# A segment softmax on one core: the running maxima laid out head by head, and one join moved ahead of a chunk's scans

## Chip, cores and metric

The kernel runs on one core of a Trainium2 chip. The metric is device time in microseconds (us) of one execution; the time of a kernel is the median of its runs.

## What is computed

The program is a stack of four graph layers over 12,500 nodes and 212,500 edges sorted by destination. The change touches one step of the last layer, the softmax over the edges that enter a node. From the reference:

```
logits = (q[dst] * k).sum(-1) / np.sqrt(dh)
seg_max = jax.ops.segment_max(logits, dst, num_segments=n)
ex = jnp.exp(logits - seg_max[dst])
denom = jax.ops.segment_sum(ex, dst, num_segments=n)
alpha = ex / denom[dst]
```

There are 16 heads (`NH3`), so each edge has 16 logits. The step in question takes, for each edge and head, the maximum over all edges with the same destination, subtracts it and takes the exponential. The division by the sum comes in a later stage.

## The kernel before

**The stages.** `build` calls the stages one after the other: ordering the edges and planning their slots, then for each layer a pass over nodes and a pass over edges, then `softmax_3`, then `edges_3_sums` and `mix_3`. Each stage is a block of its own, and the next one starts when all engines have left the one before it. `softmax_3` waits, at its end, for its stores to land.

**Slots.** The edges lie in 1760 (`NS`) rows of 128 slots. In `softmax_3` partition p holds 1760 consecutive slots, in the order of the sorted destinations, so that almost every node's edges lie side by side in one partition, and a node that crosses from one partition to the next is stitched afterwards.

**The tiles.** `L` is `[128, 1760, 17]` f32: for each slot 16 logits and one gate value. The 16 heads are worked in four chunks (`CQ`) of four heads (`HQ`). `logits(c)` is the part of `L` for chunk c: runs of 4 neighbouring elements, each run 68 bytes after the last. `M` is `[128, 2, 7040]` f32: two buffers for maxima, used in turn by even and odd chunks. `of(c)` (line 2202) is the view of a buffer with the axes slot e and head h. Before the change the buffer is `(e h)`: slot after slot with the four heads of a slot side by side, so that the elements of one head lie 16 bytes apart. `wall` is 0 inside a node and -1e30 where a node begins. `to_left` and `to_right` are bf16 rows that lie in what was the tile of source indices (`keep_src` in the profile); they are 0 where an edge's node reaches to the left or right end of its partition and hugely negative elsewhere.

**The steps of one chunk.** All are on the vector engine (DVE) unless another one is named.

- `scans(c)`: for each of the four heads a forward scan with a running maximum (line 2296, reads `wall` and `L`, writes one head of `M`), then for each head a backward scan in place (line 2298, reads `wall` and `M`). Then two tiny copies put the maxima at both ends of each partition into `ends`. For c of 2 and above it first waits for `shifted`, that is until the subtraction of chunk c-2 has been done, as it writes over the same half of `M`.
- `cross(c)`: TensorE turns `ends` over, two scans of 128 elements carry maxima across partitions (lines 2313, 2315), and TensorE turns them back.
- `join(c)`: a tiny copy of the carries out of PSUM (line 2322), then eight operations (line 2329), two for each head: `m[:, :, h] = max(reach + carry, m[:, :, h])`, where `reach` is `to_left` or `to_right`, over 1760 elements of one head. Below they are called fixes. Each bumps the semaphore `fixed`.
- The subtraction of the maxima. For chunks 0 to 2 it is one operation of GpSimd (POOL, line 2268) over 128 x 7040 elements, `L = L - M`, once all eight fixes of the chunk are done; it bumps `shifted`. For chunk 3 it is four DVE operations of 128 x 1760 (line 2351), one for each quarter of the slots.
- The exponential, on ScalarE (ACT): chunks 0 to 2 whole (line 2229), chunk 3 by quarters (line 2232). After each quarter SyncE stores that quarter of the whole of `L` (line 2219). ACT also takes the sigmoid of the gate column of `L` (line 2226), one element every 68 bytes.

**The order.** It is written out by hand at the end of DVE's part, one line for each step (lines 2334 to 2348). Each DVE operation in a chain bumps a semaphore and DVE waits for it before the next one. POOL and ACT have simple loops over the chunks, which only wait for the semaphores named. TensorE's order is fixed as well: turn ends of 0 and 1, turn back 0 and 1, then the same for 2 and 3.

Of the kernel before, what the change touches and what calls it, by code (L numbers as in the profile page):

```python
# [321 lines left out]
def after(eng, sem, j, n=0):  # L322

    if j >= n:
        eng.wait_ge(sem, j - n + 1)
# [1849 lines left out]
def softmax_3(nc, keep, dram, ins):  # L2175
# [3 lines left out]
    HQ, CQ = 4, NH3 // 4  # L2179
    PIECES = [(k * NS // 4, (k + 1) * NS // 4) for k in range(4)]  # L2180
    with ctx:
        L = st.sb("L", [P, NS, LW])
        M = st.sb("M", [P, 2, NS * HQ])
# [16 lines left out]
            return bass.AP(tensor=flat.tensor, offset=flat.offset + off, ap=[[NS, P], [1, NS + 1]])  # L2200

        def of(c):
            return M[:, c % 2, :].rearrange("p (e h) -> p e h", h=HQ)

        def logits(c):
            return L[:, :, c * HQ:(c + 1) * HQ]

        cur, prv = M[:, 0, 0:NS + 1], M[:, 0, 2 * NS:3 * NS + 1]
        with nc.Block() as block:
# [54 lines left out]
            @block.gpsimd  # L2264
            def _(pool):
                for c in range(CQ - 1):
                    pool.wait_ge(fixed, 2 * HQ * (c + 1))
                    nc.gpsimd.tensor_tensor(logits(c), logits(c), of(c), ALU.subtract).then_inc(shifted, 1)

            @block.vector  # L2270
            def _(dve):
# [17 lines left out]
                def scans(c):  # L2289

                    scan.start(c)
                    if c >= 2:
                        dve.wait_ge(shifted, c - 1)
                    m, x = of(c), logits(c)
                    for h in range(HQ):
                        scan.link(nc.vector.tensor_tensor_scan(m[:, :, h], wall[:, 0:NS], x[:, :, h], -BIG, ALU.add, ALU.max))
                    for h in range(HQ):
                        scan.link(nc.vector.tensor_tensor_scan(m[:, ::-1, h], wall[:, 1:NS + 1][:, ::-1], m[:, ::-1, h], -BIG,
                                                               ALU.add, ALU.max))
                    scan.end()  # L2300
                    after(dve, ends_turned, c, 2)
                    nc.vector.tensor_copy(ends[:, c % 2, 0, :], m[:, NS - 1, :])
                    nc.vector.tensor_copy(ends[:, c % 2, 1, :], m[:, 0, :]).then_inc(ends_ready, 1)

                def cross(c):

                    after(dve, ends_turned, c)
                    after(dve, run_ready, c, 2)
                    nc.vector.tensor_copy(endsT[:, c % 2], ps_e[0:HQ, c % 2, 0:2 * P].rearrange("p (j e) -> p j e", j=2)
                                          ).then_inc(ends_copied, 1)  # L2310
                    after(dve, ends_copied, c)
                    after(dve, carry_turned, c, 2)
                    nc.vector.tensor_tensor_scan(run[:, c % 2, 0, 1:P + 1], stopT[:, 0, :], endsT[:, c % 2, 0, :], -BIG,
                                                 ALU.add, ALU.max)
                    nc.vector.tensor_tensor_scan(run[:, c % 2, 1, 0:P][:, ::-1], stopT[:, 1, ::-1], endsT[:, c % 2, 1, ::-1],
                                                 -BIG, ALU.add, ALU.max).then_inc(run_ready, 1)

                def join(c):

                    after(dve, carry_turned, c)  # L2320
                    after(dve, fixed, 2 * HQ * c - 1, 2 * HQ)
                    nc.vector.tensor_copy(carry[:, c % 2], ps_c[:, c % 2, 0:2 * HQ].rearrange("p (j h) -> p j h", j=2)
                                          ).then_inc(carry_ready, 1)
                    after(dve, carry_ready, c)
                    fix.start(c)
                    m = of(c)
                    for j, reach in enumerate((to_left, to_right)):
                        for h in range(HQ):
                            fix.link(nc.vector.scalar_tensor_tensor(
                                out=m[:, :, h], in0=reach, scalar=carry[:, c % 2, j, h:h + 1], in1=m[:, :, h],  # L2330
                                op0=ALU.add, op1=ALU.max))
                    fix.end()
# [6 lines left out]
                cross(0)  # L2339
                cross(1)  # L2340
                join(0)
                scans(2)
                join(1)
                scans(3)
                cross(2)
                cross(3)
# [714 lines left out]
```

## Time and profile before

| what | us |
|---|---|
| time before, median of 3 runs | 14394.39 (14384.85 to 14398.37) |
| the profiled execution's own time | 14436.45 |
| its span in the trace | 14434.5 |
| DVE busy in the span | 9402.0 (65%) |
| POOL busy | 9301.9 (64%) |
| TensorE matmuls busy | 9802.7 (68%) |
| ACT busy | 4393.3 (30%) |

The profiled execution was 42.1 us longer than the median of the runs without a profile. The shares are averages over a dozen stages with different limits, so that they say little about the one stage that the change touches; what counts there is which engine each wait of that stage ends on. Its trace names lines of the kernel and its tiles (`sm_` is the prefix of this stage), POOL is GpSimd, SPq is the queue on which SyncE issues transfers. A fix or scan shows its own busy time; if it has to wait for a port to memory once it has been issued, that time is part of its duration.

### The profile page before, as it was taken

The numbers are of one execution on the slowest core, as the hardware profiler recorded it, in microseconds if no ns is written. First come the engines' busy times: TensorE is split into PE (matmuls) and PEld (weight loads), VectorE is DVE, ScalarE is ACT, GpSimd is POOL, SyncE is SP. The second block draws the span as 40 slices with busy tenths as digits, with TensorE's granted clock in tenths as the row PEclk, the third lists the DMA queues.
The fourth block names the chain that finished last, engine by engine and source line by source line (L and its number), as shares of the span: only waits on it lengthen the run. The fifth ranks groups of instructions, "written<-read, shape, count | busy, mean of one in ns | idle before, by whom it ended". The sixth has DMA issues, their size and how long they took to land. (4 is left out here: it accounts for less than half of the span.)

```text
span 14434.5 us, 262743 instructions
## 1 busy us (share of the span) xinstructions
PE 9802.7 (68%) x50542; PEld 8201.0 (57%) x50543; DVE 9402.0 (65%) x33123; ACT 4393.3 (30%) x11434; POOL 9301.9 (64%) x8716
## 2 busy tenths in 40 slices
PE   3665666798777774444444444579999999961886
PEld 1555555545666664444444444457777777751775
DVE  4677776766555555555555555567777777777777
ACT  2111111241000001111111111356666666642663
POOL 2777777204777774888888888357777777751113
PEclk9889888997555555666666666799999999985998
DMA  5444444354333333555555555556666666652885
GB/s 184 124 128 128 128 128 128 92 200 148 106 106 104 106 106 107 70 70 70 70 70 70 69 69 70 140 132 145 144 144 143 146 145 144 144 145 88 202 202 128
DMA packets 2084144, 1747.51 MB, mean 121 GB/s; under 512 B 655255, under 2 KB 1809528, under 8 KB 2069370
## 3 DMA queue, kind: packets, MB, share of 16 engines
q0 software_dynamic: 485696, 722.14, 26.0%
q1 hardware_dynamic: 1534906, 965.68, 24.0%
q10 hardware_dynamic: 63360, 57.70, 1.4%
q8 instruction: 61, 1.00, 0.0%
q14 instruction: 121, 0.99, 0.0%
HBM read 1280.80 MB, written 525.27 MB: 125 GB/s over the span
## 5 line engine op out<-in xcount | busy, mean ns | idle before, releaser
L1465 POOL DMA_INDIRECT scratch_side<-e_sums,e_index x1760 | 2783.0, 1581 | 549.3 <-issue 470.1
L1182 POOL DMA_INDIRECT e_msg<-scratch_hw,e_gidx x1760 | 1684.2, 957 | 1322.7 <-ACT e_gidx L1220 786.7
L1960 POOL DMA_INDIRECT e_skv<-scratch_skv,e_gidx x1760 | 1755.1, 997 | 665.5 <-issue 534.6
L580 POOL DMA_INDIRECT e_kv<-scratch_kv,e_gidx x1760 | 1733.4, 985 | 689.4 <-issue 512.8
L1480 PE MATMUL e_ps_j<-e_same,e_collect 128*128 128x128 f32 x3520 | 898.3, 436 | 1802.1 <-DVE e_same L1531 1802.1
L1480 PEld LDWEIGHTS e_ps_j<-e_same,e_collect 128*128 128x128 f32 x3520 | 769.3, 322 | 1922.4 <-DVE e_same L1531 1679.7
L1997 PE MATMUL e_ps_h<-l_kvq,e_spread 128*128 x3520 | 1508.0, 509 | 130.2 <-POOL e_spread L1971 75.6
L1210 PE MATMUL e_ps_a<-e_msg,e_collect 128*128 128x128 f32 x3520 | 904.0, 438 | 658.3 <-issue 378.8
L614 PE MATMUL e_ps_a<-e_vals,e_collect 128*128 128x152 f32 x3520 | 662.1, 339 | 888.3 <-DVE e_vals L701 886.7
L1210 PEld LDWEIGHTS e_ps_a<-e_msg,e_collect 128*128 128x128 f32 x3520 | 785.2, 328 | 693.1 <-issue 424.9
L614 PEld LDWEIGHTS e_ps_a<-e_vals,e_collect 128*128 128x128 f32 x3520 | 549.1, 215 | 1002.0 <-issue 575.4
L1999 PE MATMUL e_ps_h<-e_wa,e_attr 69*128 69x257 f32 x3520 | 1052.5, 380 | 0.0
L1999 PEld LDWEIGHTS e_ps_h<-e_wa,e_attr 69*128 69x128 f32 x3520 | 669.6, 190 | 520.2 <-issue 1.3
L1548 DVE CAST e_index<-e_dest 128x4 int32<-128x4 f32 x440 | 74.8, 170 | 1361.7 <-DMA scratch_side<-e_sums,e_index 1361.2
L1503 ACT COPY e_joint<-e_ps_j 128x512 f32<-128x512 f32 x440 | 257.8, 586 | 2296.7 <-PE e_ps_j L1480 2296.7
L2018 PE MATMUL e_ps_o<-e_w,e_hT 128*128 128x128 f32 x7040 | 930.1, 275 | 0.6 <-ACT e_hT L2056 0.6
L1971 POOL TENSOR_SCALAR e_spread<-e_dlr,keep_iota_col 128x256 f32<-128x256 bf16 x880 | 851.3, 967 | 115.4 <-PE e_ps_h L1999 93.2
L2056 ACT ACTIVATE e_hT<-e_ps_t,e_cols 128x256 f32<-128x256 f32 x1760 | 904.2, 569 | 0.0
L2018 PEld LDWEIGHTS e_ps_o<-e_w,e_hT 128*128 128x128 f32 x7040 | 855.1, 192 | 1.3 <-ACT e_hT L2056 1.3
L2104 DVE TENSOR_TENSOR e_xs<-e_skv,e_ps_h 128x512 f32<-128x512 f32 x880 | 604.8, 687 | 366.7 <-PE e_ps_h L1999 259.5
L630 ACT COPY e_collect<-e_ps_c 128x512 f32<-128x512 f32 x440 | 258.0, 586 | 1884.9 <-PE e_ps_c L602 1884.9
L2121 DVE CUSTOM_DVE_ANT_0 e_xn<-e_xs 128x128 f32<-128x128 f32 x3520 | 825.4, 288 | 0.1
(334 smaller groups left out, 23246.3 us busy)
## 6 DMA issues: line engine op xcount, KB each, us to landing
e_srow<-scratch_srcrow SPq DMA_DIRECT2D x440, 256.0 KB, 3.4
scratch_v<-e_vo SPq DMA_DIRECT2D x440, 256.0 KB
s_vin<-scratch_v SPq DMA_DIRECT2D x440, 256.0 KB, 3.2
scratch_hw<-m_hw SPq DMA_DIRECT2D x98, 1024.0 KB, 4.1
e_attr<-scratch_attr SPq DMA_DIRECT2D x1760, 34.0 KB
scratch_attr<-in_attr SPq DMA_DIRECT2D x68, 832.0 KB
e_dlr<-scratch_dlrow SPq DMA_DIRECT2D x440, 128.0 KB, 3.3
e_dlr<-scratch_dlrow ACTq DMA_DIRECT2D x440, 128.0 KB, 3.1
```

The lines of the kernel that those rows point to most:

```text
L580: pool.indirect_dma_start(out=kv[:, b % KB, u, :], out_offset=None, in_=dram.kv, in_offset=bass.IndirectOffsetOnAxis(ap=gidx[:, b // KB, b ...
L614: t = pe.matmul(ps_a[:, b % 2, u, 0:AC0], collect[:, b % 2, u, :], vals[:, b % 2, u, :], start=True, stop=True)
L1182: pool.indirect_dma_start(out=msg[:, b % KB, u, :], out_offset=None, in_=dram.hw, in_offset=bass.IndirectOffsetOnAxis(ap=gidx[:, b // KB, ...
L1210: t = pe.matmul(ps_a[:, b % 2, u, :], collect[:, b % 2, u, :], msg[:, b % KB, u, :], start=True, stop=True)
L1465: pool.indirect_dma_start(out=dram.side[u], out_offset=bass.IndirectOffsetOnAxis(ap=index[:, b % KB, u:u + 1], axis=0), in_=sums[:, b % KB ...
L1480: t = pe.matmul(ps_j[:, b % 2, u, :], collect[:, b % 2, u, :], same[:, b % 2, u, :], start=True, stop=True)
L1960: pool.indirect_dma_start(out=skv[:, b % B3, u, :], out_offset=None, in_=dram.skv, in_offset=bass.IndirectOffsetOnAxis(ap=gidx[:, b // B3, ...
L1971: nc.gpsimd.tensor_scalar(spread[:, b % 2, :], dlr[:, b // B3, b % B3 * G3 * P:(b % B3 + 1) * G3 * P], keep.iota_col[:, 0:1], None, ALU.is ...
L1997: pe.matmul(ps_h[:, b % 2, u, 0:KQ], spread[:, b % 2, u * P:(u + 1) * P], kvq[:, ds(ks[0][b % B3 * G3 + u] * KQ, KQ)], start=True, stop=False)
L1999: t = pe.matmul(ps_h[:, b % 2, u, GO:KQ], attr[0:KB1, b % B3, u, :], wa[0:KB1, :], start=False, stop=True)
L2018: t = pe.matmul(ps_o[:, b % 2, c, u, :], hT[:, b % 2, c, u, :], w2[:, c, :], start=True, stop=True)
L2056: t = nc.scalar.activation(hT[:, b % 2, c], ps_t[:, b % 2, c], ACT.Relu, bias=cols[:, 2 * c + 1:2 * c + 2], scale=cols[:, 2 * c:2 * c + 1])
```

## The change

Two edits, both in `softmax_3`. The view of a half of `M` becomes `(h e)`: all 1760 slots of head 0, then those of head 1, and so on, so that the elements of one head are neighbours, and the four heads of a slot are 7040 bytes apart. All users of `of(c)` follow it: the scans, the copies into `ends`, the fixes, POOL's subtraction and DVE's for the last chunk. And `join(1)` goes ahead of `scans(2)`. The number, the kinds and the sizes of instructions stay the same, and so do all waits.

```diff
@@ -2200,7 +2200,7 @@
             return bass.AP(tensor=flat.tensor, offset=flat.offset + off, ap=[[NS, P], [1, NS + 1]])
 
         def of(c):
-            return M[:, c % 2, :].rearrange("p (e h) -> p e h", h=HQ)
+            return M[:, c % 2, :].rearrange("p (h e) -> p e h", h=HQ)
 
         def logits(c):
             return L[:, :, c * HQ:(c + 1) * HQ]
@@ -2339,8 +2339,8 @@
                 cross(0)
                 cross(1)
                 join(0)
+                join(1)
                 scans(2)
-                join(1)
                 scans(3)
                 cross(2)
                 cross(3)
```

## Rows read from the trace of the kernel before

**Rows 1.** The page's first lines: span; busy us (share of span) x instructions.

```profile
span 14434.5 us, 262743 instructions
...
PE 9802.7 (68%) x50542; PEld 8201.0 (57%) x50543; DVE 9402.0 (65%) x33123; ACT 4393.3 (30%) x11434; POOL 9301.9 (64%) x8716
```

**Rows 2.** Windows of the softmax stage: start:end, length, then the columns of the first line.

```profile
core 0: us, PE busy (x) PEld busy (x) DVE busy (x) ACT busy (x) POOL busy (x), PEclk, DMA share, GB/s
...
12995.60:13022.80 27.20, 0.37 (x2) 0.29 (x2) 26.85 (x9) 0.00 (x0) 0.00 (x0) 0.50 0.00 0
13022.80:13038.50 15.70, 0.00 (x0) 0.00 (x0) 0.00 (x0) 0.07 (x1) 15.58 (x1) 0.50 0.00 0
13038.50:13069.70 31.20, 0.02 (x1) 0.02 (x2) 30.92 (x11) 7.06 (x1) 0.00 (x0) 0.50 0.00 0
...
13172.90:13188.60 15.70, 0.00 (x0) 0.00 (x0) 15.63 (x3) 0.00 (x0) 15.59 (x1) 0.50 0.00 0
13188.60:13215.60 27.00, 0.00 (x0) 0.00 (x0) 26.73 (x8) 7.08 (x1) 0.00 (x0) 0.50 0.00 0
```

**Rows 3.** Timeline of the stage: start us, us, engine, line, [idle before <-releaser].

```profile
12886.93 0.34 SPq L2212 DMA_DIRECT2D sm_M<-scratch_dstflat  x1
...
12995.67 27.06 DVE L2329 SCALAR_TENSOR_TENSOR sm_M<-keep_src,sm_carry,sm_M 128x1760 f32<-128x1760 bf16 x8
...
13022.82 15.58 POOL L2268 TENSOR_TENSOR sm_L<-sm_L,sm_M 128x7040 f32<-128x7040 f32 x1 [155.97 <-DVE sm_M L2329]
...
13038.50 15.41 DVE L2296 TENSOR_TENSOR_SCAN sm_M<-sm_wall,sm_L 128x1760 f32<-128x1760 f32 x4 [15.77 <-POOL sm_L L2268]
...
13172.94 0.17 DVE L2322 COPY sm_carry<-sm_ps_c 128x8 f32<-128x8 f32 x1
13172.99 15.59 POOL L2268 TENSOR_TENSOR sm_L<-sm_L,sm_M 128x7040 f32<-128x7040 f32 x1 [60.58 <-DVE sm_M L2329]
13173.15 42.43 DVE L2329 SCALAR_TENSOR_TENSOR sm_M<-keep_src,sm_carry,sm_M 128x1760 f32<-128x1760 bf16 x8
...
13215.61 7.70 DVE L2351 TENSOR_TENSOR sm_L<-sm_L,sm_M 128x1760 f32<-128x1760 f32 x4
...
13219.67 5.93 SPq L2219 DMA_DIRECT2D scratch_lg<-sm_L  x4
...
13258.27 13.30 POOL L2393 MEMSET l3s_nodes<- 128x15840 f32 x1 [69.70 <-POOLq L71]
```

**Rows 4.** Instructions of tile sm_M: duration ns min/median/max, first and last start, forms.

```profile
L2329 DVE SCALAR_TENSOR_TENSOR sm_M<-keep_src,sm_carry,sm_M x32: 3322/3350/18656, 12995.7 to 13212.2; 128x1760 f32<-128x1760 bf16 x32
L2296 DVE TENSOR_TENSOR_SCAN sm_M<-sm_wall,sm_L x16: 3825/3826/3828, 12930.8 to 13124.1; 128x1760 f32<-128x1760 f32 x16
L2298 DVE TENSOR_TENSOR_SCAN sm_M<-sm_wall,sm_M x16: 3825/3826/3827, 12946.3 to 13139.5; 128x1760 f32<-128x1760 f32 x16
...
L2351 DVE TENSOR_TENSOR sm_L<-sm_L,sm_M x4: 1983/1984/1993, 13215.6 to 13221.3; 128x1760 f32<-128x1760 f32 x4
L2268 POOL TENSOR_TENSOR sm_L<-sm_L,sm_M x3: 15580/15582/15585, 13022.8 to 13173.0; 128x7040 f32<-128x7040 f32 x3
...
L2280 DVE TENSOR_TENSOR_SCAN sm_M<-sm_wall x1: 3815/3815/3815, 12902.5 to 12902.5; 128x1760 f32<-128x1760 f32 x1
```

**Rows 5.** DVE groups by form, whole execution: busy us, mean ns | idle before.

```profile
L657 DVE TENSOR_SCALAR e_spread<-e_dlr,keep_iota_col 128x512 f32<-128x512 bf16 x440 | 221.7, 504 | 0.0
...
L272 DVE SCALAR_TENSOR_TENSOR cols_srct<-cols_srcf,cols_et 128x1792 int32<-128x1792 f32 x1 | 2.0, 2026 | 2.2 <-ACT cols_ew L208 2.2
```

**Rows 6.** ScalarE groups by form on tile sm_L: busy us, mean ns | idle before.

```profile
L2232 ACT ACTIVATE sm_L<-sm_L 128x1760 f32<-128x1760 f32 x4 | 7.6, 1938 | 21.9 <-DVE sm_L L2351 21.9
...
L2226 ACT ACTIVATE sm_L<-sm_L,sm_gate 128x1760 f32<-128x1760 f32 x1 | 3.5, 3503 | 0.0
```

**Rows 7.** One POOL line outside the stage, 128x512 f32, all operands in rows of neighbours.

```profile
L1645 POOL TENSOR_TENSOR m_tab<-m_tab x49: 1258/1264/1419, 9107.7 to 9471.0; 128x512 f32<-128x512 f32 x49
```

**Rows 8.** DMA issues from 13210 to 13280 us: engine op xcount, KB each, us to landing.

```profile
scratch_lg<-sm_L SPq DMA_DIRECT2D x4, 3740.0 KB, 20.9
```


## Prediction

> **What bounds the kernel now.** I read the page's first lines, then the stage that the change touches. Shares over the whole span [rows 1] decide nothing here: the softmax stage runs from 12886.93 to 13258.27 us [rows 3], 371 us or 2.6% of the span, and nothing outside it is edited. The windows [rows 2] show who works in it: after the load there is always exactly one busy engine on the path. DVE does fixes (26.85 of 27.20 us), then POOL subtracts alone for 15.58 of 15.70 us with DVE at zero, then DVE scans (30.92 of 31.20). The timeline [rows 3] says why: the scans of chunk 2 sat idle 15.77 us until POOL had done chunk 0. The same pattern repeats once with chunk 1 (POOL from 13096.82, DVE idle 15.76 us). The third subtraction looks different and costs the same: join(3) starts at 13173.15, 0.16 us behind POOL, and its eight fixes take 42.43 us instead of 27.06. The tile's rows [rows 4] put that excess into a single fix: the longest took 18656 ns against a median of 3350, 15.3 us more, which is the length of POOL's instruction. So a fix that is issued while POOL subtracts does not run beside it; it waits until POOL is done. POOL's 15.58 us is paid in full three times, twice as a semaphore wait and once as a blocked fix. DVE plus POOL, in series, is the bound of this stage up to the last subtraction; behind it come four stores [rows 3, 8].
>
> **Part 1: the fixes get neighbours.** Nothing is added or removed; 32 fixes change their stride from 16 bytes to 4. Now: 3350 ns [rows 4]. The nearest row with the same operation on neighbours is L272, 2026 ns for 1792 elements [rows 5], 1.131 ns an element, so 1990 ns for 1760. Bounds: 1990 (the stride is all of it) and 3350 (it is none of it, and the bf16 operand is the cause). I take 1990, as L657 turns 512 bf16 elements into f32 in 504 ns [rows 5], under 1 ns an element, so that bf16 by itself costs no second nanosecond. Eight fixes now take 27.06 us, 0.03 us of gap each; they would take 8 x 2.02 = 16.2. Saved: 10.9 us a join, **43.5 us for four**, all on the path, as no other engine works beside them.
>
> **Part 2: the scans.** 32 scans also get neighbours in `M`. The scan over `wall` alone already runs on neighbours and takes 3815 ns; the strided ones take 3826 [rows 4]. Gain 0.01 us each: **nothing**. It is no cover that hides it: the scan's own rate is the limit. The copies into `ends` move 4 elements; nothing.
>
> **Part 3: POOL's subtraction gets the stride instead.** Its inner loop of four heads now hops 7040 bytes in `M` for each element, where it walked neighbours. No row shows POOL with such an operand. Low bound: nothing, 15.58 us, for which speaks that it already walks `L` in runs of four with 68 bytes between runs, and still needs only (15582 - 1264) / (7040 - 512) = 2.19 ns an element, against 1264 / 512 = 2.47 with the start in a short row [rows 4, 7]. High bound: all of it slows as ACT does between L2232 (runs of four, 1938 ns) and L2226 (one element every 68 bytes, 3503 ns) [rows 6], a factor 1.81: 28.2 us. A single step of stride costs (3350 - 1990) / 1760 = 0.77 ns an element on DVE and (3503 - 1938) / 1760 = 0.89 on ACT. POOL's `M` is one operand of two and the output is not strided, so I take the smaller: 7040 x 0.77 = 5.4 us, **21.0 us** for one subtraction. As it is paid in series three times, that is **+16.2 us** (0 to +37.9).
>
> The Trainium skill speaks against the change here: "GPSIMD Engine Reference", section 7, gives a read whose inner step is over 8 bytes as about 2.9 cycles an element instead of 1.9, 50% more. By that ratio an estimate of the subtraction is 23.4 us and the sum below would be 7 us worse. No run so far shows it.
>
> **Part 4: DVE's subtraction of chunk 3** gets the same hops. Between nothing (1984 ns) and the fix's price (3350) I take 3350, the row of the same engine. Only the first quarter is on the path: its store is issued after it and its exponential, and from that store (13219.67) the stage needs 38.6 us to its end, while four stores were issued within 5.93 us [rows 3]; the median store took 20.9 us to land [rows 8]. The transfers set the end, 9.6 us each, and quarters that come every 3.4 us instead of 1.9 stay hidden under them. **+1.4 us**. If that cover were gone, it would be 5.5.
>
> **Part 5: join(1) ahead of scans(2).** This fills the 15.77 us in which DVE waits for `shifted`. But what fills it is a fix, and the fix of join(3) shows what it gets: issued behind POOL, it is blocked for POOL's whole instruction. join(0)'s last fix releases POOL, DVE does the 0.17 us copy of the carries, and the first fix of join(1) finds POOL at work, exactly as at 13172.94 to 13173.15 [rows 3]. Then join(1)'s end releases the subtraction of chunk 1, and behind the fixes on DVE is scans(2), for which `shifted` is already there. Here the two start about together: whoever is first, a scan reads `wall` and `L` as a fix reads two tiles, so I expect one to wait for the other. If a scan is first, POOL gets in after 3.8 us or at the latest when scans(3) waits for its result; the sum is the same. Bounds: nothing gained, and one subtraction fully under the 30.9 us of scans(2), 15.6 to 21.0 us gained. I take **0**, by the nearest row, the blocked fix. No DMA is moved; TensorE's and ACT's part is far from due.
>
> The Trainium skill has the same rule wider: "SBUF — State Buffer", section "Who interferes with whom", says that a DVE instruction with two SBUF inputs contends with a GpSimd instruction that reads SBUF, and the second to issue blocks until the first is done. The blocked fix agrees, 15.3 us; for a scan no run shows it yet.
>
> **Sum.** -43.5 + 16.2 + 1.4 + 0 = -25.9 us. The profiled execution would go from 14436.45 to 14410.6. It stands 42.1 us above the median of the runs; I apply the difference to the median: 14394.4 - 25.9 = **14368.5 us**, -0.18%.
>
> **Rivals.**
>
> *POOL doesn't mind the hops (under 3 us each).* For it: its 2.19 ns an element may hide a slower read, and the 68-byte hops in `L` cost it next to nothing. Against: both other engines paid. -43.5 + 1.4 = -42.1: 14352.3 us.
>
> *A subtraction runs beside the scans.* Scans take 2.17 ns an element where other DVE work takes 1.13, so a scan may leave room at the shared port. Against: the blocked fix was also no fast one. -25.9 - 21.0 = -46.9: 14347.5 us.
>
> *The fixes stay slow,* the bf16 operand being the cause. Then -43.5 is gone: +17.6, 14412.0 us. L657 speaks against it.
>
> *Slower: POOL pays a hop in full for each element.* Place: line 2268, three times in series. If each element of `M` becomes a fetch of its own that isn't overlapped with the one before, the instruction might triple, to 46.7 us: +93.5 - 42.1 = +51.4, 14445.8 us. It decides from (42.1 / 3) + 15.58 = 29.6 us for one subtraction on (4.2 ns an element). For it: no row bounds a 7040-byte hop. Against: the dearest stride in the trace costs a factor 1.81.
>
> **How the numbers follow.** A measurement of this kernel can tell about 0.2% from no change, 28.8 us. Chances: forecast 0.52, POOL unmoved 0.20, subtraction beside the scans 0.14, fixes stay slow 0.06, POOL much slower 0.08. Faster by over 28.8: the first two rivals (0.34), and that part of the forecast in which the subtraction costs under 4.4 us more (0.05): 0.39. Slower by over 28.8 needs a subtraction of 39.2 us or more: 0.05. Within: 0.56. As both signs of the 0.2% line are near, the forecast's own range: 14361 (3 us each) to 14390 (28.2 us for one subtraction). The range over the cases goes from the overlapped subtraction to the forecast's upper end, with 3 us at either end for what runs differ: 14345 to 14393; it leaves out the last two rivals, 0.14, and a little of the overlap.
>
> **What would show it.** In the profile after: L2329 with a median near 1.99 us and one fix in each of join(1) and join(3) some 20 us longer; L2268 at 21 us (15.6: first rival; over 29.6: the kernel is slower); L2296 and L2298 at 3.83; L2351 at up to 3.35 us with its stores landing no later relative to the first. For the overlap: L2268 of chunk 1 inside the scans of chunk 2, none of these longer than 3.83. I am wrong in the main step if the fixes do not fall, or if the stage shrinks by less than 15 or more than 35 us.

## The result and the profile after

The changed kernel takes 14366.24 us (median of 16 runs, 14358.58 to 14374.27) against 14392.34 for the kernel before (16 runs): 26.1 us less, ratio 0.9983 with a 95% interval of 0.9976 to 0.9990. The forecast was 25.9 us less, counted from the 14394.4 us of the first three runs: 14368.5 us, 2.3 above what was measured.

The page's first lines of the changed kernel:

```profile
span 14362.7 us, 262743 instructions
...
PE 9801.3 (68%) x50542; PEld 8199.3 (57%) x50543; DVE 9419.7 (66%) x33123; ACT 4394.2 (31%) x11434; POOL 9291.2 (65%) x8716
```

This span is 71.8 us below the one of before [rows 1], far more than the medians differ. The stage explains only a part: it starts 40.2 us earlier (12846.74 against 12886.93), though nothing ahead of it was edited. That part belongs to the two executions and not to the change: the profiled execution of before was itself 42.1 us above the median of its runs, and the one of after (14364.56 us) was not. So the stage is measured by itself, from its first load's issue (L2212) to the next stage's POOL memset or `s_window` load, which start together: 371.3 us before [rows 3], 344.9 after, **26.5 us less**, which agrees with the medians. (`s_window` is the first tile that the next stage loads.)

The timeline of the changed stage (start us, us, engine, line, [idle before <-releaser]):

```profile
12846.74 0.34 SPq L2212 DMA_DIRECT2D sm_M<-scratch_dstflat  x1
...
12955.31 16.66 DVE L2329 SCALAR_TENSOR_TENSOR sm_M<-keep_src,sm_carry,sm_M 128x1760 f32<-128x1760 bf16 x8
...
12972.00 0.17 DVE L2322 COPY sm_carry<-sm_ps_c 128x8 f32<-128x8 f32 x1
12972.05 20.90 POOL L2268 TENSOR_TENSOR sm_L<-sm_L,sm_M 128x7040 f32<-128x7040 f32 x1 [145.28 <-DVE sm_M L2329]
12972.20 37.21 DVE L2329 SCALAR_TENSOR_TENSOR sm_M<-keep_src,sm_carry,sm_M 128x1760 f32<-128x1760 bf16 x8
...
13009.45 35.91 DVE L2296 TENSOR_TENSOR_SCAN sm_M<-sm_wall,sm_L 128x1760 f32<-128x1760 f32 x4
13009.49 24.47 POOL L2268 TENSOR_TENSOR sm_L<-sm_L,sm_M 128x7040 f32<-128x7040 f32 x1 [16.54 <-DVE sm_M L2329]
...
13045.40 15.40 DVE L2298 TENSOR_TENSOR_SCAN sm_M<-sm_wall,sm_M 128x1760 f32<-128x1760 f32 x4
...
13111.06 20.17 POOL L2268 TENSOR_TENSOR sm_L<-sm_L,sm_M 128x7040 f32<-128x7040 f32 x1 [77.10 <-DVE sm_M L2329]
13111.22 36.47 DVE L2329 SCALAR_TENSOR_TENSOR sm_M<-keep_src,sm_carry,sm_M 128x1760 f32<-128x1760 bf16 x8
...
13147.73 12.87 DVE L2351 TENSOR_TENSOR sm_L<-sm_L,sm_M 128x1760 f32<-128x1760 f32 x4
...
13153.02 9.86 SPq L2219 DMA_DIRECT2D scratch_lg<-sm_L  x4
...
13191.60 0.25 SPq L2375 DMA_DIRECT2D s_window<-scratch_tk  x1
```

Compare with [rows 3]. Eight fixes alone take 16.66 us where they took 27.06. The idle time of 15.77 us ahead of the scans of chunk 2 is gone, but nothing is won by it: the fixes of join(1) take 37.21 us, 20.55 more than eight fixes alone, because POOL had started 0.15 us before them. Then the scan of chunk 2 starts 0.04 us *ahead* of POOL's second subtraction. POOL's record shows 24.47 us, that is 3.82 of waiting for this scan and 20.65 of its own, and the four forward scans take 35.91 us in place of 15.40, 20.51 more. The third meeting is as before, with 36.47 - 16.66 = 19.81 us of blocked fixes.

The tile's rows (duration ns min/median/max, first and last start, forms), which answer to [rows 4]:

```profile
L2329 DVE SCALAR_TENSOR_TENSOR sm_M<-keep_src,sm_carry,sm_M x32: 2050/2052/22594, 12955.3 to 13145.6; 128x1760 f32<-128x1760 bf16 x32
L2296 DVE TENSOR_TENSOR_SCAN sm_M<-sm_wall,sm_L x16: 3817/3824/24341, 12890.5 to 13072.5; 128x1760 f32<-128x1760 f32 x16
L2298 DVE TENSOR_TENSOR_SCAN sm_M<-sm_wall,sm_M x16: 3824/3824/3824, 12905.9 to 13088.0; 128x1760 f32<-128x1760 f32 x16
...
L2351 DVE TENSOR_TENSOR sm_L<-sm_L,sm_M x4: 3245/3406/3440, 13147.7 to 13157.2; 128x1760 f32<-128x1760 f32 x4
L2268 POOL TENSOR_TENSOR sm_L<-sm_L,sm_M x3: 20169/20897/24473, 12972.1 to 13111.1; 128x7040 f32<-128x7040 f32 x3
```

The fix went from 3350 to 2052 ns, the scans stayed, the subtractions grew on POOL from 15.58 to 20.2 to 20.9 us (the third value, 24473, contains a scan) and on DVE from 1984 to 3406 ns. The maxima of 22594 and 24341 ns are a fix and a scan that stood behind POOL.

### The profile page after: what moved, and what is told of

Read it like the earlier page. It is cut to its first block and busy times, and to the rows that moved or that the text cites. A ratio compares the mean times of both kernels' runs of the same rounds, so it can differ in the third digit from the quotient of the medians.

```text
span 14362.7 us, 262743 instructions
## 1 busy us (share of the span) xinstructions
PE 9801.3 (68%) x50542; PEld 8199.3 (57%) x50543; DVE 9419.7 (66%) x33123; ACT 4394.2 (31%) x11434; POOL 9291.2 (65%) x8716
## 5 line engine op out<-in xcount | busy, mean ns | idle before, releaser
L1997 PE MATMUL e_ps_h<-l_kvq,e_spread 128*128 x3520 | 1508.0, 509 | 108.0 <-issue 60.9
```

What stands on the lines that cost most here:

```text
L1997: pe.matmul(ps_h[:, b % 2, u, 0:KQ], spread[:, b % 2, u * P:(u + 1) * P], kvq[:, ds(ks[0][b % B3 * G3 + u] * KQ, KQ)], start=True, stop=False)
```

## Experiments

Every stage time is counted as above, in the one profiled execution of the kernel. The experiments ran on several chips, between which the same kernel differs by up to 50 us: the kernel before took 14419.14 us (median of 21 runs) on the chip of the first four experiments, 14445.51 (one execution) on that of the next three and of the last, and 14395.71 (one execution) on that of the two with 8-byte and 16-byte steps. So a ratio is always against the kernel before on the same chip, and it is given for the first four alone; the others ran once, and only their stage is read. How little a single execution of the whole kernel tells shows in "Chunk by chunk, `wall` in SBUF": it was 6.0 us under the one of before on its chip, with a stage of 349.5 us against 371.3. Line numbers shift a little where an edit added lines.

### Layout alone

```diff
                 join(0)
-                join(1)
                 scans(2)
+                join(1)
                 scans(3)
```

> The new layout of M, join(1) back behind scans(2). The stage is counted from its first load's issue (L2212) to the next stage's first (s_window): 371.3 us before, 344.9 after. Theory (the order is worth nothing, since POOL and DVE never run together here): stage 345 within 1 us, POOL about 20.5 us with DVE waiting for it by semaphore twice, whole kernel 26 us under before. Rival (part of the 26 us came from the order): stage 350 to 365.

Measured: stage 345.8 us; 14392.43 us against 14419.14, ratio 0.9981 (0.9972 to 0.9990). Of the stage's gain the layout alone has all but 1.0 us, and 0.4 us of that 1.0 lies ahead of the first scan, in the load (44.2 us against 43.8), which neither edit touches. DVE waits for POOL by semaphore twice, the first time for 21.09 us:

```profile
13023.05 15.40 DVE L2296 TENSOR_TENSOR_SCAN sm_M<-sm_wall,sm_L 128x1760 f32<-128x1760 f32 x4 [21.09 <-POOL sm_L L2268]
```

### Order alone

```diff
         def of(c):
-            return M[:, c % 2, :].rearrange("p (h e) -> p e h", h=HQ)
+            return M[:, c % 2, :].rearrange("p (e h) -> p e h", h=HQ)
```

> join(1) ahead of scans(2), M laid out as before. Theory: the first fix of join(1) is blocked for POOL's 15.6 us, a scan of chunk 2 for another 15.6; stage 371 within 1 us, no change in the kernel's time. Rival (a subtraction gets to run beside fixes or scans): stage 356 or less, kernel 15 us or more faster.

Measured: stage 370.7 us, 0.7 under before; ratio 1.0002 (0.9993 to 1.0011). Its tile rows for DVE's fixes and forward scans and for POOL:

```profile
L2329 DVE SCALAR_TENSOR_TENSOR sm_M<-keep_src,sm_carry,sm_M x32: 3322/3352/18669, 12975.8 to 13191.5; 128x1760 f32<-128x1760 bf16 x32
L2296 DVE TENSOR_TENSOR_SCAN sm_M<-sm_wall,sm_L x16: 3817/3826/19024, 12910.9 to 13103.3; 128x1760 f32<-128x1760 f32 x16
...
L2268 POOL TENSOR_TENSOR sm_L<-sm_L,sm_M x3: 15579/15584/19157, 13002.9 to 13152.3; 128x7040 f32<-128x7040 f32 x3
```

One fix of 18669 ns, one scan of 19024 ns, and one subtraction of 19157 ns that holds a scan. The waits were not removed; they changed their form from an idle engine to a long instruction.

### The subtractions on DVE

```diff
                     fix.end()
+                    if c < CQ - 1:
+                        nc.vector.tensor_tensor(logits(c), logits(c), of(c), ALU.subtract).then_inc(shifted, 1)
...
-            @block.gpsimd
-            def _(pool):
-                for c in range(CQ - 1):
-                    pool.wait_ge(fixed, 2 * HQ * (c + 1))
-                    nc.gpsimd.tensor_tensor(logits(c), logits(c), of(c), ALU.subtract).then_inc(shifted, 1)
```

> The changed kernel with the subtractions of chunks 0 to 2 on DVE, right behind each join, POOL idle. Theory (DVE is stopped for the whole of each subtraction anyway): a subtraction of 7040 elements takes 4 x 3.4 = 13.6 us of DVE in place of 20.3 us blocked; 3 x 6.7 = 20 us off: stage 325 us, kernel about 46 us under before. Rival (POOL does take real work off DVE): three times 13.6 us are added instead, stage 365 or more.

Measured: stage 321.0 us; 14367.29 us against 14419.14, ratio 0.9965 (0.9951 to 0.9979). The fixes and the moved subtraction:

```profile
L2323 DVE SCALAR_TENSOR_TENSOR sm_M<-keep_src,sm_carry,sm_M x32: 2050/2052/2052, 12978.2 to 13144.1; 128x1760 f32<-128x1760 bf16 x32
...
L2328 DVE TENSOR_TENSOR sm_L<-sm_L,sm_M x3: 12098/12125/12545, 12994.9 to 13116.9; 128x7040 f32<-128x7040 f32 x3
```

No fix is long any more. 7040 elements take 12.1 us, 1.5 less than the 13.6 expected, so that the stage is 4 us shorter than forecast. So POOL took no work off DVE at all: each of its instructions stopped DVE for 19.8 to 20.6 us, longer than the 12.1 to 12.5 us that DVE needs to do the same work.

### wall in PSUM, chunk by chunk

This asks what about a DVE instruction makes it collide. The scans read `wall` from PSUM, so that only one of their two inputs is in SBUF, and the order puts scans, never fixes, behind the release of POOL.

```diff
+        ps_w = st.ps("ps_w", [P, 4 * 512])
...
+                made.link(nc.vector.tensor_copy(ps_w[:, 0:NS + 1], wall[:]))
...
-                        scan.link(nc.vector.tensor_tensor_scan(m[:, :, h], wall[:, 0:NS], x[:, :, h], -BIG, ALU.add, ALU.max))
+                        scan.link(nc.vector.tensor_tensor_scan(m[:, :, h], ps_w[:, 0:NS], x[:, :, h], -BIG, ALU.add, ALU.max))
...
+                for c in range(1, CQ):
+                    scans(c)
+                    cross(c)
+                    join(c)
```

The backward scan is edited in the same way, TensorE turns in the same order, chunk by chunk, and two other PSUM tiles are made smaller to make room. The copy of `wall` takes 2.00 us, but it falls into the wait for the load of `L`, which shrinks from 18.47 to 16.48 us.

> The changed kernel with wall copied to PSUM and read from there by the 32 scans, and the order scans, cross, join for each chunk in turn, so that the scans of chunk c+1 follow the join of chunk c. Theory (POOL is blocked by, and blocks, only DVE instructions that read two SBUF operands): each subtraction runs beside scans that take 30.9 us; 60.9 us of blocked time go, about 5 us of waits for the carries across partitions come on the path: stage about 289 us, kernel about 82 us under before. Rival (any DVE instruction is blocked by POOL): one scan of each chunk grows by 20 us, stage about 350.

Measured: stage 289.7 us; 14332.75 us against 14419.14, ratio 0.9943 (0.9929 to 0.9956). This version beats both kernels, by 86 us over before. Its rows for the fixes, the forward scans and POOL:

```profile
L2326 DVE SCALAR_TENSOR_TENSOR sm_M<-keep_src,sm_carry,sm_M x32: 2050/2052/2053, 12948.9 to 13114.5; 128x1760 f32<-128x1760 bf16 x32
L2293 DVE TENSOR_TENSOR_SCAN sm_M<-sm_ps_w,sm_L x16: 3823/3824/3825, 12915.2 to 13077.8; 128x1760 f32<-128x1760 f32 x16
...
L2264 POOL TENSOR_TENSOR sm_L<-sm_L,sm_M x3: 20657/20773/20911, 12965.6 to 13066.3; 128x7040 f32<-128x7040 f32 x3
```

and the first subtraction in its timeline:

```profile
12965.58 15.40 DVE L2293 TENSOR_TENSOR_SCAN sm_M<-sm_ps_w,sm_L 128x1760 f32<-128x1760 f32 x4
12965.63 20.91 POOL L2264 TENSOR_TENSOR sm_L<-sm_L,sm_M 128x7040 f32<-128x7040 f32 x1 [114.70 <-DVE sm_M L2326]
12981.01 15.40 DVE L2295 TENSOR_TENSOR_SCAN sm_M<-sm_ps_w,sm_M 128x1760 f32<-128x1760 f32 x4
```

The first one lies at 12965.63 to 12986.54, wholly inside the scans of chunk 1 (12965.58 to 12996.4), and neither engine is slowed: the longest scan is 3825 ns, the longest fix 2053, and POOL takes 20.7 to 20.9 us, about as beside a blocked DVE.

### Chunk by chunk, wall in SBUF

The same order, without the PSUM edit.

> The same order as the kernel with wall in PSUM (scans, cross, join for each chunk in turn), but wall stays in SBUF. Theory (the second SBUF operand is what blocks): the first or second scan of each of chunks 1 to 3 is longer by 20 us, or POOL's instruction by a scan's length; stage about 349 us, 4 us over the changed kernel's 344.9 for the carries. Rival (the order gave the gain): stage about 289.

Measured: stage 349.5 us. Forward scans and POOL:

```profile
L2291 DVE TENSOR_TENSOR_SCAN sm_M<-sm_wall,sm_L x16: 3824/3824/24340, 12958.5 to 13181.4; 128x1760 f32<-128x1760 f32 x16
...
L2263 POOL TENSOR_TENSOR sm_L<-sm_L,sm_M x3: 23743/23972/24467, 13008.9 to 13149.9; 128x7040 f32<-128x7040 f32 x3
```

The scans are blocked again, by about 20 us each time. This kernel and the last one have the same order and differ in where `wall` is read, so that all of the 60 us between them come from that. The order by itself costs 4.6 us against the changed kernel's 344.9, for the carries.

### wall in PSUM, order as in the changed kernel

> The changed kernel, order unchanged, with wall in PSUM for the scans. Theory: only the subtraction of chunk 1, which meets the scans of chunk 2, gets hidden (20.5 us); those of chunks 0 and 2 still block the fixes of joins 1 and 3, which read two SBUF operands. Stage 324.5 us, the 16 scans of L2299 (forward) all at 3.82. Rival: no scan is freed unless all are, stage 345.

Measured: stage 324.6 us, 20.3 under the changed kernel: one subtraction of three is hidden. Fixes, forward scans and POOL:

```profile
L2332 DVE SCALAR_TENSOR_TENSOR sm_M<-keep_src,sm_carry,sm_M x32: 2051/2052/22594, 13018.9 to 13188.9; 128x1760 f32<-128x1760 bf16 x32
L2299 DVE TENSOR_TENSOR_SCAN sm_M<-sm_ps_w,sm_L x16: 3818/3824/3825, 12954.1 to 13115.6; 128x1760 f32<-128x1760 f32 x16
...
L2270 POOL TENSOR_TENSOR sm_L<-sm_L,sm_M x3: 20401/20692/20898, 13035.6 to 13154.1; 128x7040 f32<-128x7040 f32 x3
```

The two kinds of instruction part ways in one kernel: no scan is over 3825 ns, while a fix still reaches 22594.

### What the hops cost POOL

```diff
-                    nc.gpsimd.tensor_tensor(logits(c), logits(c), of(c), ALU.subtract).then_inc(shifted, 1)
+                    nc.gpsimd.tensor_tensor(logits(c), logits(c), M[:, c % 2, :].rearrange("p (e h) -> p e h", h=HQ),
+                                            ALU.subtract).then_inc(shifted, 1)
```

> The changed kernel with POOL reading M in the order of memory, so that it subtracts maxima of other slots and heads; its exponential takes zero times the result. All other instructions as in the changed kernel. Theory (the hops in M are all that POOL's longer time is): 15.6 us for a subtraction, stage 344.9 - 14.0 = 331 us. Rival (POOL is slower for another reason, such as neighbouring DVE work): stays near 20.5.

Measured: stage 329.9 us, 15.0 under the changed kernel. POOL:

```profile
L2268 POOL TENSOR_TENSOR sm_L<-sm_L,sm_M x3: 15581/15583/19157, 13035.0 to 13163.4; 128x7040 f32<-128x7040 f32 x3
```

15.58 us, what it was before, so that DVE's change of layout has no other effect on POOL. (The diff leaves out one more edited line, the factor 0.0 in ACT's exponential of chunks 0 to 2.) Then the step was varied, with the subtraction cut into two instructions and then into four:

```diff
+                    n = NS // 2
+                    steps = M[:, c % 2, :].rearrange("p (k s) -> p s k", s=2)
+                    for s in range(2):
+                        part = logits(c)[:, s * n:(s + 1) * n, :]
+                        t = nc.gpsimd.tensor_tensor(part, part, steps[:, s, :].rearrange("p (e h) -> p e h", h=HQ),
+                                                    ALU.subtract)
+                    t.then_inc(shifted, 1)
```

> The changed kernel with each POOL subtraction in two instructions of 3520 elements that read M with a step of 2 elements (8 bytes); it subtracts maxima of other slots and heads, and its exponential takes zero times the result. If the price is paid from 8-byte steps on (each element a fetch of its own): about 2 x 10.3 us. If only steps over 8 bytes are dear: 2 x 7.9 = 15.8 us. If only far hops are: 15.8 as well.

```profile
L2272 POOL TENSOR_TENSOR sm_L<-sm_L,sm_M x6: 8617/10369/12192, 12975.4 to 13114.9; 128x3520 f32<-128x3520 f32 x6
```

> The same with four instructions of 1760 elements and a step of 4 elements (16 bytes), the one that the DVE fixes had before. If steps over 8 bytes are dear whatever their length: 4 x 5.2 us, about 20.8 in all. If only a far hop (7040 bytes) is dear: 4 x 4.05 = 16.2.

```profile
L2335 DVE SCALAR_TENSOR_TENSOR sm_M<-keep_src,sm_carry,sm_M x32: 2050/2052/6919, 12959.5 to 13147.2; 128x1760 f32<-128x1760 bf16 x32
...
L2272 POOL TENSOR_TENSOR sm_L<-sm_L,sm_M x12: 5221/6980/8797, 12976.3 to 13132.1; 128x1760 f32<-128x1760 f32 x12
```

In POOL's rows the first number, the shortest, is POOL undisturbed; the others hold a fix or scan that got in between two POOL instructions. A step of 8 bytes: 2 x 8.6 = 17.2 us for 7040 elements, 1.6 over neighbours, so that none of the expectations for it was met. A step of 16 bytes: 4 x 5.2 = 20.9 us, as much as the hops of 7040 bytes. These sums hold one and three more starts of an instruction than a whole subtraction has; by the prediction's own rows a start is 1264 - 512 x 2.19 ns, about 0.14 us (an estimate), so that 17.1 and 20.5 us are left. So 16 and 7040 bytes cost about the same here; distances between them were not tried. (The stages took 333.4 and 342.3 us.)

### The bf16 operand

```diff
-                    for j, reach in enumerate((to_left, to_right)):
+                    for j, reach in enumerate((wall[:, 0:NS], wall[:, 1:NS + 1])):
```

> The changed kernel with the fixes reading wall (f32, SBUF) in place of the bf16 rows, so that the stitched maxima are others. The fix took 2052 ns where 1990 was forecast. Theory (the stride was all of the gain and bf16 costs nothing): 2052 within 10 ns. Rival (bf16 explains the 62 ns): 1990, stage 2 us shorter.

```profile
L2329 DVE SCALAR_TENSOR_TENSOR sm_M<-sm_wall,sm_carry,sm_M x32: 2051/2052/22594, 13004.7 to 13195.0; 128x1760 f32<-128x1760 f32 x32
```

2052 ns again, stage 345.1 us: the type of that operand costs nothing.

## Why the prediction was right, and where its terms were off

The saving came out 0.2 us from the forecast, partly by luck: two terms were off by about 2 us each, in opposite directions.

- **What bounds the stage.** Right. POOL's time is paid in series with DVE's: with the three subtractions moved to DVE the changed kernel's stage is 24 us shorter, with all three run beside the scans 55 us.
- **Fixes.** Right in kind: the stride was the cause, and bf16 was not. The size was a little too large. The fix takes 2052 ns, not 1990, so that a join saves 27.06 - 16.66 = 10.4 us and four save 41.6, not 43.5. The row it was scaled from, L272, writes integers and reads two f32 rows; the run with `wall` in place of the bf16 rows excludes the type of the input. It also has its factor as a constant in the instruction, where the fix reads a carry from a tile, and two rows of the kernel before differ in this alike:

```profile
L233 DVE SCALAR_TENSOR_TENSOR plan_bv<-plan_incl,plan_offs,plan_cnt 128x13 f32<-128x13 f32 x1 | 0.2, 233 | 0.0
L227 DVE SCALAR_TENSOR_TENSOR plan_cnt<-plan_ab 128x13 f32<-128x13 f32 x1 | 0.2, 174 | 0.0
```

L233 reads its scalar from `plan_offs`, L227 has the constant 1.0, and they are 59 ns apart at 13 elements. That points to the scalar's operand as the last 62 ns; no experiment shows it.
- **Scans.** Right: 3824 ns against 3826, nothing.
- **POOL.** Right in kind, the term over-sized: 5.4 us more for one subtraction was forecast, and DVE was stopped for 20.55 + 20.51 + 19.81 = 60.9 us in place of 15.77 + 15.76 + 15.37 = 46.9, so +14.0 rather than +16.2. With 20.17 to 20.90 us for one subtraction, a hop costs POOL 0.65 to 0.76 ns an element, against the 0.77 taken over from DVE, where it turned out to be (3350 - 2052) / 1760 = 0.74. Nothing said that one engine's price would nearly hold for the other; it was the nearest row, and that it served is luck. (The pair on ACT that set the upper bound differs in its function as well as in its stride, a sigmoid against an exponential, so that no row shows its 0.89 ns to be the stride alone.) The Trainium skill, "GPSIMD Engine Reference", section 7, has a read whose inner step is over 8 bytes at 50% more, by which the estimate was 23.4 us. The runs show 29 to 34% for the whole subtraction at 7040 bytes, about the same at 16, and about 10% at a step of 8 bytes, up to which that section has reads at the fast rate.
- **DVE's subtraction.** 3.41 us a quarter where 3.35 was taken, and 3.25 for the first one, the only one on the path. The first store left 5.29 us after the last fix where it left 4.06, +1.2 against +1.4 forecast, and from it to the next stage passed 38.6 us both times: the transfers did cover the other three quarters.
- **The order.** Right: worth 0.7 and 1.0 us of stage in the two pairs of kernels that differ by it alone, 0.8 and 0.6 without the load ahead of the first scan. The step that was least certain, whether a scan collides as a fix does, held: the scan was first, POOL got in after 3.8 us, and the next scan stood behind it. The reason that the Trainium skill gives, "SBUF — State Buffer", section "Who interferes with whom", is two inputs in SBUF. The runs agree: with `wall` in PSUM the longest scan is 3825 ns, with `wall` in SBUF, in the same order, 24340.

Sum as measured: -41.6 + 14.0 + 1.2 = -26.4 us, against 26.5 in the stage and 26.1 in the medians. Of the rivals, the unmoved POOL fell by its 15.58 us with neighbours beside the 20.2 to 20.9 of the changed kernel, the slow fixes by 2052 ns, the overlap with scans by the scan of 24341 ns; and POOL at 29.6 us was never near.

## What to carry to other kernels

Before work is moved to GpSimd to relieve the vector engine, look whether the vector instructions that run meanwhile read two operands from SBUF: if they do, the work isn't shared but stands in line, and a dependence that seems to cost idle time comes back as one very long instruction when the order is changed. Moving one operand of the scans to PSUM, in an order that puts only scans beside GpSimd, freed all of it here, 60 us of a stage of 350. And a layout should be chosen for the many passes on the path, counting what the one pass that now jumps pays, in series if it must be.

## What the runs showed of the hardware that was not expected

- GpSimd and the vector engine do not share out a collision: they take turns by whole instructions. When POOL's work was cut into four instructions and DVE's chain was ready, they alternated (the run with a step of 16 bytes), and the longest POOL record was 8.8 us, its own 5.2 and most of a scan's 3.8; the longest fix was 6.9 us, its own 2.05 and the 4.9 that were left of one POOL instruction.
- What GpSimd pays for a step in one of its two inputs rises from 15.6 to 17.2 to 20.9 us for 7040 elements at 4, 8 and 16 bytes, and is no higher at 7040 bytes (20.2 to 20.9).
- A scan over 1760 elements takes 3.82 us whether its operands are neighbours (3815 ns), `M` has a step of 16 bytes and `L` one of 68 (3826), or `wall` is in PSUM (3824).
- One vector subtraction of 7040 elements that hops in `M` took 12.1 us twice and 12.5 once, where 13.6 was expected from four quarters of 3.4. In the same run four quarters took 12.88 us together, so that the most that one large instruction saved is 0.8 us. Three starts fewer account for up to 0.5 of it, if a start is no more than the 0.17 us of a copy of 4 elements (an estimate).
